# Turning half of the attention probabilities with VectorE blocks and DMA in place of TensorE

### Which function is being tuned?

```python
xn = layer_norm(x, gamma, beta)                       # (16, 512, 128)
q, k, v = heads(xn @ Wq), heads(xn @ Wk), heads(xn @ Wv)
att = einsum('bhid,bhjd->bhij', q, k) / 8 + alibi_bias # (b, 16, 512, 512)
p = softmax(att, axis=-1)
out = einsum('bhij,bhjd->bhid', p, v)                 # sums over the keys j
x = x + merge_heads(out) @ Wo                         # all in float32
```

### What was edited?

For 14 of the 16 pairs (all but the first and the last) ScalarE writes the second head's exponentials to `spun` in an order of 32-wide blocks, VectorE transposes each 32x32 block in place, and 16 DMAs on SyncE's queue carry the blocks to the partitions of their keys, into `moved`. The first head is turned by TensorE as before. Since the blocks arrive in another order of queries, the copies of the first head and the scaling of the output permute their columns to match. Pairs 0 and 15 are turned by TensorE for both heads. The order of scores, biases and exponentials within a pair changes so that the second head comes first, and the work in each engine's queue is reordered; SyncE's broadcast of the inverse sums now stands behind the side loads.

```diff
--- before.py
+++ after.py
+    WHOLE = (0, G - 1)
...
-    PT = sb("PT", [P, 2, PTN, S])
+    PT = sb("PT", [P, PTN, S])
+    spun = sb("spun", [P, 2, NT * S])
...
+    def place(g, q, h):
+        return 8 * g + 4 * (q // 2) + 2 * (1 - h) + q % 2
+    def whole(g):
+        return g in WHOLE
+    def wholes(g):
+        return sum(whole(i) for i in range(g))
+    def move_count(g):
+        return 16 * GROUPS * GROUPS * sum(not whole(i) for i in range(g % 2, g + 1, 2))
+    def blocks(g):
+        return spun[:, g % 2, :].rearrange("p (b q j) -> p b q j", q=NT, j=BLK)
+    def rows(g):
+        return spun[:, g % 2, :].rearrange("p (q k) -> p q k", q=NT)
+    def by_groups(row):
+        return row.rearrange("p (a q j) -> p q a j", a=GROUPS, q=NT)
+    def by_tiles(row):
+        return row.rearrange("p (q a j) -> p q a j", a=GROUPS, q=NT)
...
+            def move_blocks(g):
+                sp.wait_ge(blocks_turned, NT * (g + 1 - wholes(g)))
+                if g >= 2:
+                    sp.wait_ge(pv_done, NT * (g - 1))
+                for a in range(GROUPS):
+                    for b in range(GROUPS):
+                        sp.dma_start(moved[b * BLK:(b + 1) * BLK, g % 2, :, a * P:(a + 1) * P],
+                                     spun[a * BLK:(a + 1) * BLK, g % 2, :].rearrange("r (k b c) -> r b k c", b=GROUPS, c=P)[:, b])\
+                            .then_inc(blocks_moved[g % 2], 16)
             for g in range(G):
+                if not whole(g):
+                    move_blocks(g)
                 sp.wait_ge(rinv_turned, g + 1)
                 for i in range(P // BLK):
                     sp.dma_start(r_rows[g % 2, :, i * BLK:(i + 1) * BLK],
                                  rinvT[i * BLK:i * BLK + 2 * NT, g % 2, :]).then_inc(r_written, 16)
-                sp.wait_ge(r_written, P // BLK * 16 * (g + 1))
-                if g >= 1:
-                    sp.wait_ge(out_scaled, g)
-                rows = r_rows[g % 2].rearrange("(h q) t -> h (q t)", h=2)
-                for h in range(2):
-                    sp.dma_start(Rs[h * DH:(h + 1) * DH, :], rows[h:h + 1, :].broadcast_to([DH, S]))\
-                        .then_inc(r_spread[g % 2], 16)
...
+            def turn_blocks(g, k):
+                if not (0 <= g < G and whole(g)):
+                    return
+                if k == 0:
+                    pe.wait_ge(exp_done, place(g, NT - 1, 1) + 1)
+                    if g >= 1:
+                        pe.wait_ge(pt_copied[0], NT * g)
+                elif wholes(g) or k:
+                    pe.wait_ge(pt_copied[1], NT * wholes(g) + k)
+                for q in range(NT):
+                    ins = nc.tensor.transpose(pt_ps[:, 1, q * P:(q + 1) * P],
+                                              rows(g)[:, q, k * P:(k + 1) * P], ident[:])
+                ins.then_inc(turned[1], 1)
...
+                if whole(g):
+                    pe.wait_ge(pt_copied[1], NT * wholes(g) + k + 1)
                 if k == 0:
+                    if not whole(g):
+                        pe.wait_ge(blocks_moved[g % 2], move_count(g))
                     pe.wait_ge(v_copied, NT * (g // NT + 1))
                     if g >= 1:
                         pe.wait_ge(out_scaled, g)
-                for h in range(2):
+                for h, turned_rows in enumerate((PT[:, n % PTN, :], moved[:, g % 2, k, :])):
                     c = (2 * (g % NPAIR) + h) * DH
-                    ins = nc.tensor.matmul(o_ps[ROWS[h], :], V[:, k, c:c + DH], PT[:, h, n % PTN, :],
...
+                    if h == 0:
+                        act.wait_ge(turned[0], NT * (g - 1))
+                    elif whole(g - 2):
+                        act.wait_ge(turned[1], NT * wholes(g - 1))
+                    else:
+                        act.wait_ge(blocks_moved[g % 2], move_count(g - 2))
                 i = NT * h + q
-                nc.scalar.activation(prob[:, g % 2, i, :], biased[:, n % BIASED, :], ACT.Exp, bias=negmax[:, n % 16:n % 16 + 1],
-                                     scale=-1.0, accum_out=sums[:, g % 2, i:i + 1]).then_inc(exp_done, 1)
+                into, of = prob[:, g % 2, q, :], biased[:, n % BIASED, :]
+                if h == 1:
+                    into = rows(g)[:, q, :]
+                if h == 1 and not whole(g):
+                    into, of = blocks(g)[:, :, q, :], of.rearrange("p (b r) -> p b r", r=BLK)
+                nc.scalar.activation(into, of, ACT.Exp, bias=negmax[:, n % 16:n % 16 + 1], scale=-1.0,
+                                     accum_out=sums[:, g % 2, i:i + 1]).then_inc(exp_done, 1)
...
+                nc.scalar.activation(by_groups(PT[:, n % PTN, :]), by_tiles(pt_ps[:, 0 if whole(g) else n % 2, :]),
+                                     ACT.Copy).then_inc(pt_copied[0], 1)
...
-            def take_odd(g, k):
-                if not 0 <= g < G:
-                    return
-                n = NT * g + k
-                dve.wait_ge(turned[1], n + 1)
-                if n >= PTN:
-                    dve.wait_ge(pv_done, n - PTN + 1)
-                nc.vector.tensor_copy(PT[:, 1, n % PTN, :], pt_ps[:, 1, :]).then_inc(pt_copied[1], 1)
+            def turn_in_blocks(g, q):
+                if not 0 <= g < G or whole(g):
+                    return
+                dve.wait_ge(exp_done, place(g, q, 1) + 1)
+                block_rows = blocks(g)[:, :, q, :]
+                nc.vector.transpose(block_rows, block_rows).then_inc(blocks_turned, 1)
+            def next_turn_in_blocks(g, q):
+                if g >= 1:
+                    turn_in_blocks(g, q)
+            def take_blocks(g, k):
+                if not (0 <= g < G and whole(g)):
+                    return
+                dve.wait_ge(turned[1], NT * wholes(g) + k + 1)
+                if g >= 2:
+                    dve.wait_ge(pv_done, NT * (g - 1))
+                nc.vector.tensor_copy(by_groups(moved[:, g % 2, k, :]), by_tiles(pt_ps[:, 1, :]))\
+                    .then_inc(pt_copied[1], 1)
...
-                nc.vector.tensor_tensor(oT[:, g % OTN, :], o_ps[:], Rs[:], ALU.mult).then_inc(out_scaled, 1)
+                nc.vector.tensor_tensor(by_tiles(oT[:, g % OTN, :]), by_groups(o_ps[:]), by_tiles(Rs[:]), ALU.mult)\
+                    .then_inc(out_scaled, 1)
...
-        per = -(-len(side_loads) // NPAIR)
+        per = -(-len(side_loads) // (NPAIR + NT))
...
-            prob = sb("prob", [P, 2, 8, S], c1)
-            wqkv1 = prob[:, 1].rearrange("p i k -> p (i k)")[:, 0:3 * C]
+            arena = sb("prob", [P, 4, NT, S], c1)
+            prob, moved = arena[:, 0:2], arena[:, 2:4]
+            wqkv1 = arena[:, 1:3].rearrange("p n i k -> p (n i k)")[:, 0:3 * C]
...
```

More of the change, by code:

```diff
@@ L46, with global_attention @@
     scale_rope: object
-def global_attention(nc, ctx, X, H, norm, ident, dist, gb, prob, wqkv, xnT, wo, load, load_beside, loaded, side):
+def global_attention(nc, ctx, X, H, norm, ident, dist, gb, prob, moved, wqkv, xnT, wo, load, load_beside, loaded,
+                     side):
     def sb(name, shape, dt=F32):
@@ L122, in global_attention @@
     pt_copied = [sem("pt_copied_act"), sem("pt_copied_dve")]
+    blocks_turned = sem("blocks_turned")
+    blocks_moved = [sem("blocks_moved_a"), sem("blocks_moved_b")]
     pv_done = sem("pv_done")
@@ L146, in value_slot @@
         return NT + g if 0 <= g < 3 * NT else None
+    GROUPS = P // BLK
+    def place(g, q, h):
[14 more added lines that the diff above has]
+        return row.rearrange("p (q a j) -> p q a j", a=GROUPS, q=NT)
     def lump_slot(g):
@@ L211, in _ @@
                     side.third(sp, g - NPAIR)
+                sp.wait_ge(r_written, P // BLK * 16 * (g + 1))
+                if g >= 1:
+                    sp.wait_ge(out_scaled, g)
+                inverse = r_rows[g % 2].rearrange("(h q) t -> h (q t)", h=2)
+                for h in range(2):
+                    sp.dma_start(Rs[h * DH:(h + 1) * DH, :], inverse[h:h + 1, :].broadcast_to([DH, S]))\
+                        .then_inc(r_spread[g % 2], 16)
             for spread in r_spread:
@@ L267, in scores @@
                     for h in range(2):
-                        n = 8 * g + 2 * q + h
+                        n = place(g, q, h)
                         if i == 0 and n >= SC_BANKS:
@@ L275, in scores, with turn @@
                             ins.then_inc(score_done[h], 1)
-            def turn(g, k, h):
+            def turn(g, k):
                 if not 0 <= g < G:
                     return
-                if g == 0 and k == 0:
+                n = NT * g + k
+                bank = 0 if whole(g) else n % 2
+                if n == 0:
                     pe.wait_ge(v_copied, NT)
                 if k == 0:
-                    pe.wait_ge(exp_done, 8 * g + 7 + h)
-                if NT * g + k >= 1:
-                    pe.wait_ge(pt_copied[h], NT * g + k)
-                for q in range(NT):
-                    ins = nc.tensor.transpose(pt_ps[:, h, q * P:(q + 1) * P],
```

(159 more changed lines are left out.)

### What did one profiled run look like?

One profiled execution on the slowest core, in us unless ns is written; L12 is line 12 of the kernel. 1 busy time (PEld: TensorE's weight loads), 2 busy tenths in 40 slices (PEclk: granted clock), 3 DMA queues, 4 the chain that ended last, 5 costly groups with the idle time before them and its releaser, 6 DMA issues. The chain is left out here.

```text
span 441.9 us, 10032 instructions; the slowest of 8 cores (437.8 to 441.9 us)
## 1 busy us (share of the span) xinstructions
PE 403.7 (91%) x3257; PEld 285.1 (65%) x3257; DVE 348.7 (79%) x1214; ACT 306.8 (69%) x830; POOL 159.6 (36%) x157
## 2 busy tenths in 40 slices
PE   3899989999999999999998888888989898998996
PEld 1356656666666865675566556766777777776785
DVE  2686677777778667868863589999999999999964
ACT  2677686667678566857753356867989898989752
POOL 1540015000000000000000378887868778888620
PEclk9999999999999999999999999999999999999999
DMA  6302303122111011101100011030201020201011
GB/s 160 125 8 77 81 30 78 30 52 57 37 29 48 22 31 48 49 0 51 49 24 25 1 24 25 3 85 3 48 8 45 7 56 6 56 8 32 22 36 37
DMA packets 21911, 17.83 MB, mean 40 GB/s; under 512 B 10806, under 2 KB 16100, under 8 KB 21860
## 3 DMA queue, kind: packets, MB, share of 16 engines
q1 hardware_dynamic: 21440, 16.93, 14.8%
q10 hardware_dynamic: 420, 0.26, 0.3%
HBM read 11.94 MB, written 0.59 MB: 28 GB/s over the span
## 5 line engine op out<-in xcount | busy, mean ns | idle before, releaser
L587 DVE CUSTOM_DVE_ANT_0 biased<-sc_ps,dist 128x512 f32<-128x512 f32 x128 | 83.8, 684 | 17.2 <-PE sc_ps L272 17.2
L463 ACT ACTIVATE prob<-biased,negmax 128x512 f32<-128x512 f32 x128 | 91.4, 719 | 3.5 <-DVE negmax L587 3.5
L493 ACT ACTIVATE PT<-pt_ps 128x512 f32<-128x512 f32 x64 | 37.9, 592 | 58.9 <-PE pt_ps L288 55.5
L288 PE MATMUL pt_ps<-ident,prob 128*128 128x128 f32 x512 | 68.5, 275 | 2.2 <-DVE PT L635 1.3
L288 PEld LDWEIGHTS pt_ps<-ident,prob 128*128 128x128 f32 x512 | 58.1, 141 | 14.9 <-issue 4.7
L978 POOL MEMSET w_kT<- 128x512 f32 x1 | 0.5, 525 | 175.2 <-POOLq L152 175.2
L635 DVE COPY PT<-pt_ps 128x512 f32<-128x512 f32 x64 | 44.0, 687 | 23.4 <-PE pt_ps L288 21.6
L309 PE MATMUL o_ps<-PT,V 128*64 128x512 f32 x256 | 59.9, 601 | 1.2 <-DVE PT L635 0.8
L1576 ACT ACTIVATE w_prob<-w_biased,w_negmax 128x128 f32<-128x128 f32 x128 | 49.8, 396 | 14.9 <-DVE w_negmax L1809 14.9
L1033 POOL TENSOR_TENSOR w_prob<-w_prob,w_rinv 128x512 f32<-128x512 f32 x32 | 35.4, 1107 | 20.0 <-DVE w_rinv L1818 19.3
L309 PEld LDWEIGHTS o_ps<-PT,V 128*64 128x64 f32 x256 | 16.4, 136 | 32.5 <-issue 21.0
(11 more groups left out here) (219 smaller groups left out, 983.4 us busy)
## 6 DMA issues: line engine op xcount, KB each, us to landing
Rs<-r_rows SPq DMA_DIRECT2D x32, 128.0 KB, 3.0
w_V_even<-w_V SPq DMA_DIRECT2D x28, 128.0 KB, 2.3
r_rows<-rinvT SPq DMA_DIRECT2D x64, 1.0 KB
l_rope<-in_c_rope_dram SPq DMA_DIRECT2D x2, 512.0 KB, 5.2
xnT<-in_L_ffn_wqkv_dram SPq DMA_DIRECT2D x3, 256.0 KB, 3.4
spare_third<-in_L_ffn_wqkv_dram SPq DMA_DIRECT2D x3, 256.0 KB, 3.1
l_w<-in_L_ffn_w_dram SPq DMA_DIRECT2D x2, 341.0 KB
prob<-in_L_attn_Wv_dram SPq DMA_DIRECT2D x2, 256.0 KB, 9.5
```

The costliest lines, as they stand in the source:

```text
L288: ins = nc.tensor.transpose(pt_ps[:, h, q * P:(q + 1) * P], prob[:, g % 2, NT * h + q, k * P:(k + 1) * P], ident[:])
L463: nc.scalar.activation(prob[:, g % 2, i, :], biased[:, n % BIASED, :], ACT.Exp, bias=negmax[:, n % 16:n % 16 + 1], scale=-1.0, accum_out=s ...
L493: nc.scalar.activation(PT[:, 0, n % PTN, :], pt_ps[:, 0, :], ACT.Copy).then_inc(pt_copied[0], 1)
L587: nc.vector.tensor_tensor_reduce(out=biased[:, n % BIASED, :], in0=sc_ps[:, n % SC_BANKS, :], in1=dist[:, c:c + S], scale=slope(head), sca ...
```

### What were the times without the change?

| what | value |
|---|---|
| median of 3 runs | 455.82 us (443.51 to 456.33) |
| profiled execution, its own time | 443.77 us |
| its span, slowest core (all cores 437.8 to 441.9) | 441.9 us |
| TensorE matmul busy | 403.7 us (91%) |
| VectorE busy | 348.7 us (79%) |
| ScalarE busy | 306.8 us (69%) |
| GpSimd busy | 159.6 us (36%) |
| DMA, whole span | 17.83 MB in 21911 packets, mean 40 GB/s |

### What did the forecast say?

The prediction took TensorE to bound the global stage. The first seven moved pairs gain about 3 us and the later ones 14; 17 less than 443.8 gives 427 us, and it expected 428, range 410 to 446.

### Faster or slower?

Change in run time: +7.8%.

The changed kernel takes 478.51 us (median of 4 runs, 476.91 to 481.51); the kernel before took 443.51 to 456.33 us beside it. The ratio to the kernel before is 1.078, with a 95% interval of 1.067 to 1.089, so it is slower by about 34 us.

The account below looks back on a forecast made before the run.

Parts of the forecast that it names:

- The bound where the change acts: Global stage: TensorE, busy 29.8 to 30.0 of 30 us, sets the pace; taking work from it shortens the stage.
- The 29 us that the sum let leave TensorE: Second head's turns in 14 pairs: 224 transposes at 0.131 us each would leave TensorE.
- The exchange on VectorE: VectorE swaps four copies of 0.688 us for four block transposes of the same 512 columns, taken to cost the same.
- The cost of an issue: SyncE's queue: an issue takes 0.415 to 0.57 us, so a pair's 16 moves take 6.6 to 9.1 us.
- The rest of the queue's sum: SyncE's queue besides moves, per pair: 1.66 us writes, about 2 waiting for them, 1.07 broadcast, 0.57 a side load.
- the 2 us put down as waiting: SyncE's queue: about 2 us a pair spent waiting for the writes.
- The sum against the bound: SyncE's queue at 12 to 14.5 us a pair, against pairs of 12.8 us early and 14.9 later.
- gain little, perhaps 0.5 us: First seven moved pairs of the global stage: each gains perhaps 0.5 us; later ones most of their 2.1 us.
- The other side: Issues cost 0.6 us and more, landing exposed: 15.5 us a pair, about 468 us; slower by over 2%: 0.14.
- Its second condition: In the opposite case, the moves' landing is exposed ahead of each product; no separate size given.

### Why was the prediction wrong?

The forecast was 428 us (410 to 446) and faster; the kernel takes 478.51 us, 7.8% slower. The main cause is the issuing of 16 DMAs a pair on SyncE's queue: they made that queue the bound, at 15.7 us a pair where the kernel before stepped in 12.8 early in the stage. Over the moved pairs the step was 16.1 us on average, before 13.6. Carrying the same bytes with 4 DMAs a pair (which leaves the blocks on the wrong partitions) took 441.06 us, 37 us less; carrying a quarter of the bytes with 16 took 470.88 us; leaving out VectorE's block transposes with the 16 issues kept took 476.35 us; adding 16 unneeded issues a pair to the kernel before, with the broadcast of the inverse sums behind the side loads, took it from 444.66 to 468.57 us. The last leaves about 10 us of the loss that no run put down to one cause.

- **The bound where the change acts.** The prediction said that TensorE sets the pace and that what is taken from it shortens the stage. This step failed too, though it is not what made the kernel slower. In the kernel before it was busy 30.0 us of 30 early in the stage; that was read rightly. That what is taken from TensorE comes off the stage did not hold: with 4 DMAs a pair in place of 16, and TensorE 16 transposes a pair lighter, the step was 13.0 us against 12.8 early in the stage and 14.2 against 14.8 later, and TensorE idled 3 us of 30. Leaving out VectorE's block transposes as well gave 12.4 us early (436.82 us in all): ScalarE's in-order string of 9.5 us, plus 2.9 us in which TensorE makes products and scores and VectorE the first bias. That is within 0.4 us of the step before, where ScalarE too stood without work for 2.7 us a step, waiting for TensorE's turns. The 29 us that the sum let leave TensorE were worth 3.6 us in the kernel with 4 DMAs a pair (441.06 against 444.66). The runs show the size; that it is ScalarE's string is read from the traces and was not tried by shortening it.
- **The exchange on VectorE.** Four copies for four block transposes at equal cost: right, 688 ns against 706.
- **The cost of an issue: the step that failed.** The prediction took 0.415 to 0.57 us for one, from writes of 1 KB and a load, and so 6.6 to 9.1 us for the 16 moves. A move took 0.63 to 0.72 us in all rounds but one (10.1 to 11.5 us for 16; one round took 12.7). The rest of the queue's sum was 5.3 us and came out at 5.2, but by luck: the writes behind the moves took 0.50 us each instead of 0.42, and the 2 us put down as waiting, for which no row stood, were filled by side loads, four to five of them a pair up to the tenth pair where one was counted. In the round that starts at 138.71 us, 10.5 + 2.0 + 1.7 + 1.1 us and 0.4 us of small gaps make 15.7. Had it been summed with 0.65 us an issue, it would have read 15.7 us.
- **The sum against the bound.** Even the estimate made, 12 to 14.5 us a pair for the queue, has its middle at 13.3, above the 12.8 of the early steps. The prediction wrote "gain little, perhaps 0.5 us" for these pairs where the middle of its own numbers said a loss of about that size.
- **The other side.** The opposite case that was named, issues of 0.6 us and more and 15.5 us a pair, 468 us, is what happened, with 16.1 us a pair and 10 us more in all. Its second condition, that the landing of the moves is exposed ahead of the product, is seen (TensorE idles up to 3.3 us ahead of it, 13.9 us over ten pairs), but as a consequence of the late issues.

The Trainium skill (Perfetto Trace Analysis, What "DMA-bound" means) counts as one kind of DMA-bound a kernel whose issuing queue is one solid row of DMA slices, and says that these slices are the making of descriptors, not the moving of data. The trace agrees that it is not the moving: the queue was solid while the DMA engines were busy 37 to 47% of the time, and a quarter of the bytes changed the 16 issues from 10.5 to 9.8 us. But the time hardly followed the number of pieces described either: 0.61, 0.65 and 0.68 us an issue for 32, 128 and 512 of them.

The Trainium skill (DMA: Bandwidth & Descriptors, Issuing engines are not separate DMA queues) calls the time to initiate a DMA usually small relative to the DMA itself. Here a move landed 2.1 us after its issue and the issue took 0.65 us, about a third of that; 16 of them add up in one queue while the landings overlap, and the measured 15.7 us round decides.

### What carries over to other kernels?

Sum a DMA queue as an engine: issues times their measured time, at the shape that will be issued, plus everything that stands in the same queue, against the step of the stage; if the upper half of that range is above the step, forecast a loss. Count DMAs before bytes when the pieces are small. Whether issuing part of the moves from another engine's queue would help was not tried; the kernel with a quarter of the issues, 441.06 us, suggests how little there was to win, 0.8%. And an engine that is busy 30.0 of 30 us doesn't yet promise the gain: add up the in-order string of each other engine plus the wait in each step that the change leaves in place, and take the largest of these sums as an estimate of the step that remains. Here that sum, 9.5 + 2.9 us, is read from the run without block transposes; as a rule it was not tested.

### What did the runs show of the hardware?

- Issuing a move from SBUF to SBUF on SyncE's queue took nearly the same time whatever it described: 0.61 us for 32 runs of 512 bytes (16 KB), about 0.65 for 128 runs (64 KB), 0.68 for 512 runs (256 KB). From issue to landing it was 1.8, 2.1 and 3.2 us. Other issues on the same queue were shorter: 0.42 us for a 1 KB write before and 0.50 in the changed kernel, 0.55 for one of the two broadcasts of a pair.
- The granted clock of TensorE was 1.00 in this stage before and 0.94 in the changed kernel, in each 30 us from 90 to 180 us. Behind 3.34 us of idle time the pairs of product matmuls started 0.86 us apart (136.02 to 136.87), from 138.55 on again 0.43 us apart: the lower of the clock's two levels, 1.2 GHz, and then 2.4. Behind 0.84 us of idle time, in the next step, they started 0.43 to 0.45 us apart from the first. The lower level cost about 4 x 0.43 = 1.7 us in that step. It doesn't seem to have cost the kernel time, as SyncE's queue didn't wait for it: the block transposes of the pair whose moves begin at 154.42 had ended by 150.2.
